# A low part on GpSimd, an early load and a matrix in halves: reordering the first two pairs of a conditioned LoRA layer

### Which function is being tuned?

```python
w = weights[conditions]                              # one 128x128 matrix per example
x = x + einsum('bct,bcd->bdt', x, w)                 # 128 examples of 128x1024
H = einsum('btd,od->bto', x, W)                      # W is 1024x1024
xa = einsum('btd,brd->btr', x, A[adapter_idx])       # rank 16, 8 adapters
delta = einsum('btr,bor->bto', xa, Bm[adapter_idx])
x = x + (H + delta * scalings[adapter_idx][:, None, None])
```

### What was edited?

GpSimd computes the second pair's `wc_lo` ahead of the third pair's left sums. The load of A21 (block 1 of the first pair) is issued ahead of the scalings; the first product does two steps of A11, then two of A21, and so on, instead of alternating, and ScalarE and VectorE split W in the same order. N4 is subtracted and split in halves, TensorE waits for the second half only at its third step, and in the second pair the first final moves from product 5 to product 6, the second behind product 6. The first copies of outputs move behind the split of N4 on VectorE. Three warm-up matmuls are added.

```diff
             load_x0(0)
             sp.dma_start(adapter_sb[:, :], adapter).then_inc(idx_loaded, 16)
             sp.dma_start(cond_sb[:, :], cond).then_inc(idx_loaded, 16)
-            sp.dma_start(scal[:, :], scalings).then_inc(scal_loaded, 16)
             load_x0(1)
             load_x0(2)
             load_x0(3)
             sp.dma_start(b_raw, b_t).then_inc(b_loaded, 16)
+            sp.dma_start(scal[:, :], scalings).then_inc(scal_loaded, 16)
...
-                for _ in range(10):
+                for _ in range(13):
                     nc.tensor.matmul(xa_ps[:, 0:P], ident[:, :], ident[:, :], start=True, stop=True)
...
-                for k in range(KH):
-                    pe.wait_ge(w_lo_ready, k + 1)
-                    if k == 0:
-                        pe.wait_ge(x0_lo_ready, 1)
-                    mm = first_product(a_ps[1], 0, 0, k, True)
-                    if k == KH - 1:
-                        mm.then_inc(first_done, 1)
-                    if k == 0:
-                        pe.wait_ge(x0_lo_ready, 2)
-                    mm = first_product(a_ps[0], 1, 0, k, True)
-                mm.then_inc(first_done, 1)
+                pe.wait_ge(x0_lo_ready, 1)
+                for kk in range(2):
+                    for block in range(2):
+                        for k in (2 * kk, 2 * kk + 1):
+                            if block == 0:
+                                pe.wait_ge(w_lo_ready, k + 1)
+                            elif k == 0:
+                                pe.wait_ge(x0_lo_ready, 2)
+                            mm = first_product(a_ps[1 - block], block, 0, k, True)
+                        if kk == 1:
+                            mm.then_inc(first_done, 1)
...
                     for k in range(KH):
+                        if second and s == 6 and k == 2:
+                            pe.wait_ge(w_lo_ready, 14)
                         mm = product_step(s, 1 - slot, k)
...
-                product(5, final_z11)
+                product(5, None if second else final_z11)
...
-                product(6, final_z22)
+                product(6, final_z11 if second else final_z22)
+                if second:
+                    final_z22()
...
             x0_high(0)
-            act.wait_ge(eye_added, 1)
-            w_high(0, slice(0, 512))
-            x0_high(1)
-            for k in range(1, KH):
+            for k in range(KH):
                 act.wait_ge(eye_added, k + 1)
                 w_high(0, slice(512 * k, 512 * (k + 1)))
+                if k == 1:
+                    x0_high(1)
...
-            act.wait_ge(t_ready, 5)
-            w_high(6)
+            for h in range(2):
+                act.wait_ge(t_ready, 5 + h)
+                w_high(6, slice(1024 * h, 1024 * (h + 1)))
+            x_high(6, 1, 0, 0, second=True)
             z_high(1, Z11, a_ps[1])
-            x_high(6, 1, 0, 0, second=True)
...
-                    dve.wait_ge(t_ready, 5)
+                    dve.wait_ge(t_ready, 6)
...
             x0_low(0)
-            w_low(0, 1, slice(0, 512))
-            x0_low(1)
-            for k in range(1, KH):
+            for k in range(KH):
                 w_low(0, k + 1, slice(512 * k, 512 * (k + 1)))
+                if k == 1:
+                    x0_low(1)
...
-            right_sum(N4, B21, T2)
-            out_copy(0, Z12, first=True)
+            for h in range(2):
+                cols = slice(1024 * h, 1024 * (h + 1))
+                right_sum(N4[:, cols], B21[:, cols], T2[:, cols])
             x_low(5, 1, 0)
+            w_low(6, 13, slice(0, 1024))
             z_sum(1, Z11, a_ps[1])
-            out_copy(0, Z21, first=True)
-            z_low(1, Z11, a_ps[1])
-            w_low(6, 13)
             x_low(6, 1, 0)
             z_sum(1, Z22, a_ps[1])
+            w_low(6, 14, slice(1024, 2048))
+            out_copy(0, Z12, first=True)
+            z_low(1, Z11, a_ps[1])
+            out_copy(0, Z21, first=True)
             x_low(0, 2, 1)
...
             left_sums(1, 0, 0, second=True)
             wc_eye(1)
+            wc_low(1)
             left_sums(2, 1, 0)
-            wc_low(1)
             wc_eye(2)
```

### What does the profiler show before the change?

How to read it: one execution, slowest core, us unless ns; L and a number is a source line. 1 busy time by engine, 2 the same in 40 slices (tenths; PEclk the granted TensorE clock), 3 DMA queues, 4 the chain that set the end, 5 groups by cost and what they waited for, 6 DMA issues and landing times.

```text
span 1548.1 us, 29232 instructions
## 1 busy us (share of the span) xinstructions
PE 1532.4 (99%) x8481; PEld 1262.0 (82%) x8481; DVE 875.0 (57%) x1170; ACT 629.9 (41%) x1231; POOL 465.0 (30%) x459
## 2 busy tenths in 40 slices
PE   8899999999999999999999999999999999999998
PEld 7688888888888888888888888888888888888887
DVE  6855555545556555555465565555655655545554
ACT  5534334444344343444343444434434344434342
POOL 4432332323323223223232232232232322323320
PEclk9999999999999999999999999999999999999999
DMA  8545445454454444544544544445445445444442
GB/s 266 159 150 156 141 154 160 142 162 119 149 183 132 149 141 149 161 147 147 167 122 149 180 136 149 130 152 169 139 147 163 134 149 174 136 155 126 148 150 82
DMA packets 119360, 232.99 MB, mean 150 GB/s; under 512 B 17842, under 2 KB 50612, under 8 KB 119348
## 3 DMA queue, kind: packets, MB, share of 16 engines
q1 hardware_dynamic: 118772, 231.81, 47.8%
q10 hardware_dynamic: 576, 1.05, 0.2%
HBM read 164.10 MB, written 68.68 MB: 150 GB/s over the span
## 4 chain that ended last, share of the span: by engine, by line
PE 96%; issue 1%; POOL 1%; SPq 1%; DMA 1%; DVE 0%; ACT 0%; POOLq 0%
PE a_ps L305 44%; PE b_ps L305 22%; PE c_ps L305 11%; PE xa_ps L314 4%; PE out_ps L329 4%; PE out_ps L331 4%; PE out_ps L330 4%; PE a_ps L321 2%; PE b_ps L321 1%; PE c_ps L321 1%; DMA wc_raw<-cond_w_dram 1%; POOL x_sum L860 0%; POOL wc_lo L881 0%; POOL wc_raw L876 0%; POOL x_sum L867 0%
## 5 line engine op out<-in xcount | busy, mean ns | idle before, releaser
L305 PE MATMUL a_ps<-w_parts,x_hi 128*128 128x512 f32 x2016 | 620.6, 389 | 0.0
L305 PEld LDWEIGHTS a_ps<-w_parts,x_hi 128*128 128x128 f32 x2016 | 378.4, 188 | 78.6
L305 PE MATMUL a_ps<-w_parts,x_lo 128*128 128x512 f32 x1008 | 392.1, 389 | 0.0
L305 PE MATMUL b_ps<-w_parts,x_hi 128*128 128x512 f32 x1008 | 315.2, 394 | 0.0
L710 DVE TENSOR_TENSOR x_lo<-x_sum,x_hi 128x512 fp32r<-128x512 f32 x252 | 189.7, 753 | 115.8 <-ACT x_hi L511 115.6
L305 PEld LDWEIGHTS b_ps<-w_parts,x_hi 128*128 128x128 f32 x1008 | 187.3, 188 | 43.7 <-issue 6.3
L305 PEld LDWEIGHTS a_ps<-w_parts,x_lo 128*128 128x128 f32 x1008 | 189.2, 188 | 39.3
L305 PE MATMUL b_ps<-w_parts,x_lo 128*128 128x512 f32 x504 | 196.5, 390 | 0.0
L525 ACT CAST z_parts<-m 128x512 fp32r<-128x512 f32 x128 | 79.6, 622 | 283.5 <-DVE m L727 283.5
L881 POOL TENSOR_TENSOR wc_lo<-wc_raw,wc_hi 128x256 fp32r<-128x256 f32 x64 | 50.2, 784 | 461.2 <-ACT wc_hi L560 461.2
L727 DVE TENSOR_TENSOR m<-c_ps,m 128x512 f32<-128x512 f32 x64 | 44.2, 691 | 214.4 <-PE c_ps L321 214.4
(11 more groups left out here) (83 smaller groups left out, 1878.2 us busy)
## 6 DMA issues: line engine op xcount, KB each, us to landing
b_sel<-b_scratch SPq DMA_DIRECT2D x512, 128.0 KB, 2.7
out_dram<-arena SPq DMA_DIRECT2D x256, 256.0 KB, 2.8
x_raw<-x_t_dram SPq DMA_DIRECT2D x32, 1024.0 KB, 5.7
arena<-x_t_dram SPq DMA_DIRECT2D x31, 1024.0 KB, 5.0
a_sel<-a_t_dram SPq DMA_DIRECT2D x128, 128.0 KB, 4.9
wc_raw<-cond_w_dram SPq DMA_DIRECT2D x128, 64.0 KB, 3.1
arena<-w_t_dram SPq DMA_DIRECT2D x2, 1024.0 KB, 9.3
arena<-w_t_dram ACTq DMA_DIRECT2D x4, 256.0 KB, 5.5
```

The lines of the kernel that those rows point to most:

```text
L305: mm = nc.tensor.matmul(bank[:, :], lhs[s][:, t], w_parts[s][:, v, k, :], start=OPENS[s] and k == 0 and v == 0 and lhs is x_hi, stop=k == ...
```

### How long did it take before?

| what | value |
|---|---|
| median time | 1548.58 us |
| profiled execution, time | 1549.94 us |
| profiled execution, span | 1548.1 us |
| TensorE busy | 1532.4 us (99%) |
| VectorE busy | 875.0 us (57%) |
| ScalarE busy | 629.9 us (41%) |
| GpSimd busy | 465.0 us (30%) |
| share of TensorE in the chain that ended last | 96% |
| mean granted clock | 0.995 |

### Did it help?

About level: a run takes 0.24% less time than it did.

The changed kernel takes 1544.59 us (median, 1544.06 to 1545.33); the kernel before takes 1548.58 us in the same comparison. The ratio is 0.9976, 95% interval 0.9967 to 0.9985: 4.0 us faster. The forecast was 1540.3 us, in a range from 1536.5 to 1544.5.

The account below looks back on a forecast made before the run. The prediction took TensorE, busy 99% of the span, as the bound, with its few waits at the start. Savings of 5.3 and 3.0 us sum to 8.3 us: 1548.58 - 8.3 = 1540.3 us, range 1536.5 to 1544.5.

Parts of the forecast that it names:

- Term one: Second pair's condition matrix: moving its low part ahead saves 5.1 us wait plus 1.2 clock, less 1.0 new waiting: 5.3 us.
- the estimate of 1.0 us for new waiting: After the condition-matrix wait goes, TensorE next needs a low part from VectorE, busy 5.90 of 6.00 us: 1.0 us lost.
- Term two: Program start: about 1.0 us of the A21 low-part wait goes and 2.0 us of clock returns: 3.0 us.
- Its first steps: Program start: 1.0 of the 2.0 us A21 wait goes; clock stays up, worth half of 4.00 us at 12 to 16.
- the step that the next stage starts as much earlier: After the start: VectorE and ScalarE, idle there for TensorE, begin the next stage as much earlier; no separate size.
- The side figures: Whole time: nearer 1543 us if the clock still falls at the start, nearer 1538 if VectorE's queue gives no new wait.
- The strongest way to the other side: First output copies behind N4's low-part halves hold VectorE and stores; second pair waits more, clock falls longer: about 1552 us; slower 0.03.

### Why was the prediction right in direction and too large in size?

**Direction and mechanism held.** The forecast was 8.3 us, in two terms: 5.3 us for the moved low part of the condition matrix, 3.0 us for the start. It said that the waits of the first two pairs are what counts, because later pairs repeat a full schedule. TensorE is still busy 99% of the span, the waits of 5.1 us (for the condition matrix's low part) and 2.0 us (for the low part of A21) went, and the time fell by 4.0 us, from 1548.58 to 1544.59, just above the range. Both terms of the sum were mis-sized.

**The main cause: the move of GpSimd's `wc_low` is worth 3.3 us and not 5.3, since TensorE then waits for VectorE, which GpSimd's sums hold up.** With that move alone the kernel took 1545.42 us: the 5.1 us and the low clock behind them were gone, but three new waits for VectorE of 1.4, 1.4 and 0.8 us stood in their place, where 1.0 us had been allowed for. With the start of the change alone (load order, warm-up products, order of the first product's steps) 1547.62 us (1.1 us, not clear of noise); with everything 1544.59 us. Most of the gain is the one moved instruction. N4 put back in one piece gave 1545.26 us, within the noise. The new order of VectorE's queue and the later finals were not tried apart; as 3.3 and 1.1 are already more than 4.0, no gain of theirs can be seen.

**Term one, 5.3 us (5.1 of wait and 1.2 of clock, less 1.0 of new waiting), was worth about 3.0** (1547.62 - 1544.59, start alone against all). The step that failed is the estimate of 1.0 us for new waiting. In the changed kernel it became 4.5 us: 2.6 us ahead of product 5 of the second pair's seven, 0.3 us later, and 1.6 us of clock, as the twelve matmuls behind the wait took 4.34 us (56.62 to 60.96) instead of 2.72. A second mis-sizing went the other way: the clock behind the old wait cost 2.0 us, not 1.2 (which counted six matmuls), as 32 matmuls from there on took 9.25 us (63.75 to 73.00), which at 0.227 us each are 7.26. (In a second profile of the unchanged kernel it cost 2.9.) So the profiles give 5.1 + 2.0 - 4.5 = 2.6 us.

**Why VectorE was late is settled by taking GpSimd's work away.** VectorE and GpSimd hold each other up. With GpSimd's left sums of the third pair cut to 8 of 512 columns, the subtraction N4 took 2.36 us instead of 4.55, the low part for product 5 took 0.68 instead of 1.75, the wait ahead of product 5 and the low clock were gone, and the time was 1541.46 us. So these sums cost the changed kernel about 3.1 us. (That this is only 1.2 us from the forecast confirms nothing: this kernel leaves the sums out.) In the kernel before, the same sums ran beside the same subtraction, but there the subtraction had started 0.32 us first and it was the sum that took 3.12 us, while N4 took 2.28.

What turned it round is the move itself: `wc_low`, now early, runs beside the low part that VectorE writes ahead of N4, and that low part takes 1.23 us instead of 0.68. GpSimd's first sum kept its place, 0.92 us behind the start of that low part before and 0.98 us after; N4, which follows the low part, slid from 0.60 to 1.15 us behind it. So the sum now begins 0.17 us ahead of N4. All five kernels with the move have that low part at 1.22 or 1.23 us, the two without it have 0.68 or 0.69.

The Trainium skill, SBUF — State Buffer, "Who interferes with whom", states that a VectorE instruction with two inputs in SBUF contends with a GpSimd instruction that reads SBUF, and that the order of issue decides which one blocks. The traces agree: 2.28 us where N4 came first, 3.37 and 3.38 us in one piece where it came second.

VectorE and GpSimd held each other up in the kernel before too: the `wc_low` that the forecast read as 2.74 us long took 1.02 us once it was moved, and the low part of N4 that VectorE wrote beside it and the last sum took 3.35 us, against 2.28 us in the kernel with the move alone.

**That VectorE's queue was merely in the wrong order fell as a rival.** It would have left N4 at over 4 us with the sums cut; it took 2.36. But order does not cure it either: with the sums held until the low part for product 5 is written, the kernel took 1543.57 us, and 2.3 us of waits for the low parts of Z came instead. VectorE has 14 us of work without a gap from 50 to 64 us in the changed kernel; what GpSimd takes from it is in good part waited for somewhere.

**Term two, 3.0 us for the start (1.0 of the wait for A21, 2.0 of clock), was worth about 1.1**, which is not clear of noise. Its first steps came: the wait for A21 went, all 2.0 us of it, and the clock at 12 to 16 us rose from 0.50 to 1.00. Two things failed.

The first is the price, taken from one execution. In a second profile of the unchanged kernel the clock there was 0.84, and the first pair's low-rank product started at 16.54 us instead of 18.42. The changed kernel starts it at 14.33, so the lead is 4.1 us by the one profile and 2.2 by the other. The Trainium skill, TensorE: Matmul & The Clock Gate, "Part 1: The HAM clock gate", says that the number of slow matmuls varies between runs of the same kernel; the two profiles agree (0.50 and 0.84).

The second is the step that the next stage starts as much earlier. Against the second profile the lead of 2.2 us is down to 0.4 us at 34 us, where TensorE uses the low-rank operands that were stored to DRAM and loaded back (34.15 and 34.51 us); the changed kernel has by then waited 0.7 and 1.6 us for loads. The loads of the operands were issued at 27.89 us, in the unchanged kernel at 28.94 and 28.08: they wait for the last store, which was issued 3.9 us sooner than in the second profile but took 7.5 us to land instead of 3.7. The DMA engines were full there in both (busy share 0.98 or more from 8 to 24 us). That this is what made the store slow is argued, not shown; no run took load off them. By product 4 of the second pair the lead is 1.3 us again (51.12 and 52.45), as the unchanged kernel waits 1.1 us ahead of the first pair's finals and the changed one does not.

**The side figures do not follow from the sum.** The forecast named 1543 us for a clock that still falls at the start, and 1538 for no new wait on VectorE. By its own terms these are 1542.3 us (2.0 more) and 1539.3 us (1.0 less).

**The strongest way to the other side did not come.** Copies of the first outputs, moved behind the split of N4, were to hold VectorE and the stores so long that the kernel became slower, about 1552 us, a figure that no sum stands behind. They take 0.68 us each, at 61.01 and 62.20 us, and the final behind them starts at 62.77 without a wait in the list.

### What carries over to other kernels?

When a wait is taken from the path, look at what the engine that was off the path has in its queue then: here it had 14 us without a gap, and an estimate of 1 us for the new waiting became 4.5. Moving work earlier on GpSimd also decides which of two instructions on GpSimd and VectorE starts first, and a lead of 0.2 to 0.4 us went with which one was stretched. A lead won in one stage need not reach the next: here the DMA engines were full, a store that was issued 3.9 us sooner landed hardly sooner, and of 2.2 us 0.4 was left. A price that is read from a low clock needs a second profile of the same kernel, and the profiled execution's own time beside the median says how far it may be off.

### What did the runs show of the hardware?

- GpSimd's sums of 128x8 took 0.32 us when begun just ahead of VectorE's subtraction in halves of 128x1024, and 1.06 and 1.18 us beside those halves: the time went with the VectorE instruction beside them and not with their own size, so even a tiny operation is held up.
- In the second pair, behind the single waits of 2.6 us (changed kernel) and 5.1 us (kernel before), the granted clock was 0.50 (1.2 of 2.4 GHz) for the first matmuls; behind single waits of 1.4 us (N4 in one piece) and 1.5 us (GpSimd's sums held back) it stayed at 1.00. That is what these profiles showed, no more.
- Two executions of the unchanged kernel spent the start of the program at different clocks (0.50 and 0.84 at 12 to 16 us), 1.9 us apart at 17 us and 0.9 us at the end.
- A store of 256 KB took 7.5 us from issue to landing when issued at 20.27 us, and 3.6 and 3.7 us in executions that issued it at 25.14 and 24.21; all landed within 1 us of each other.
